# Closing engine blocks without GpSimd's drain, and barriers made of semaphores only

### What does this kernel compute?

```python
scores = x @ Wg + bg                       # 12544 tokens, 8 experts
topk_vals, topk_idx = jax.lax.top_k(scores, 2)
gates = softmax(topk_vals)
h = gelu(x @ W1[e] + b1[e])                # for the two experts of each token
expert_out = h @ W2[e] + b2[e]
out = sum over the two experts of gate * expert_out
```

### What was edited?

Each block is opened with a flag that leaves GpSimd's drain out of the block's close, and the barrier after the clearing of semaphores is made of semaphores alone, without the engines' drains. The clearing itself is not changed. The same edit of the block's opening stands in all seven places.

```diff
     def __exit__(self, *error):
         if error[0] is None:
             self.nc.clear_and_free_semaphores(self.held)
-            self.nc.all_engine_barrier()
+            self.nc.all_engine_barrier(sem_only=True)
...
-    with PhaseSemaphores(nc, "constants") as sem, nc.Block() as block:
+    with PhaseSemaphores(nc, "constants") as sem, nc.Block(no_gpsimd_drain=True) as block:
...
-        block = ctx.enter_context(nc.Block())
+        block = ctx.enter_context(nc.Block(no_gpsimd_drain=True))
```

### Where does the old version spend its time?

The page is one execution under the profiler, slowest core; times in us unless marked ns, Lnnn a source line. Parts: engine busy times, 40 slices in busy tenths (PEclk is TensorE's granted clock), DMA queues, the critical chain, the costliest instruction groups (busy, mean ns, idle before and its releaser), DMA issues. The chain is left out here.

```text
span 2133.0 us, 52256 instructions
## 1 busy us (share of the span) xinstructions
PE 1710.3 (80%) x16077; PEld 1186.6 (56%) x16077; DVE 1545.7 (72%) x4552; ACT 1423.4 (67%) x3231; POOL 1427.1 (67%) x1538
## 2 busy tenths in 40 slices
PE   6999999799999467777735878777874599999974
PEld 3555555588877345555522445444543477777753
DVE  4888888678887556656634888888875488888854
ACT  4777777588888445545504998899874377777750
POOL 3656556468888737767771588888877377767765
PEclk9999999799999689989956999999986799999985
DMA  6100000211111256656561111211101577777738
GB/s 117 25 0 0 0 0 1 85 62 46 45 45 48 90 150 182 177 160 181 163 245 31 36 61 58 89 60 50 55 29 39 192 233 231 232 228 227 232 116 360
DMA packets 162929, 233.72 MB, mean 110 GB/s; under 512 B 60033, under 2 KB 122742, under 8 KB 155279
## 3 DMA queue, kind: packets, MB, share of 16 engines
q1 hardware_dynamic: 134382, 170.16, 26.6%
q0 software_dynamic: 26880, 52.27, 7.3%
q10 hardware_dynamic: 1440, 8.59, 1.0%
HBM read 155.37 MB, written 79.23 MB: 110 GB/s over the span
## 5 line engine op out<-in xcount | busy, mean ns | idle before, releaser
L2603 POOL DMA_INDIRECT expert_out<-moe_yr,moe_to x448 | 495.4, 1106 | 256.7 <-DVE moe_yr L2582 134.9
L1154 POOL DMA_INDIRECT expert_rows<-d_row,d_pos x392 | 384.0, 980 | 105.2 <-issue 93.0
L2518 ACT ACTIVATE moe_ah<-moe_hps,moe_w 128x512 f32<-128x512 f32 (+1 forms) x336 | 230.4, 686 | 203.0 <-PE moe_hps L2468 200.3
L2559 DVE TENSOR_TENSOR moe_hl<-moe_ah,moe_hh 128x512 fp32r<-128x512 f32 (+1 forms) x336 | 235.8, 702 | 101.2 <-ACT moe_hh L2523 95.4
L1375 PE MATMUL scales_ptps<-ident,scales_pr 113*128 113x113 f32 x512 | 97.9, 291 | 104.0 <-DVE scales_sc L1483 53.3
L550 POOL TENSOR_TENSOR window_pr<-window_pr,window_rc 113x392 f32<-113x392 f32 x128 | 109.0, 852 | 106.6 <-DVE window_rc L494 106.6
L2466 PE MATMUL moe_hps<-moe_xh,moe_w 128*128 128x512 f32 (+1 forms) x336 | 138.7, 413 | 34.1 <-DMA moe_w<-moe_split 27.0
L1375 PEld LDWEIGHTS scales_ptps<-ident,scales_pr 113*128 113x128 f32 x512 | 59.8, 147 | 153.0 <-POOL scales_pr L1614 63.4
L2478 PE MATMUL moe_yps<-moe_hh,moe_w 128*128 128x512 f32 (+1 forms) x336 | 143.8, 428 | 0.9 <-DVE moe_hl L2559 0.9
L538 POOL TENSOR_TENSOR window_sc<-window_sc,window_mx 113x392 f32<-113x392 f32 x128 | 107.8, 842 | 50.3 <-DVE window_mx L468 49.4
L2454 PE MATMUL moe_xps<-ident,moe_xb 128*128 128x128 f32 x448 | 72.9, 287 | 83.8 <-DMA moe_xb<-expert_rows 83.7
(11 more groups left out here) (283 smaller groups left out, 5038.2 us busy)
## 6 DMA issues: line engine op xcount, KB each, us to landing
moe_w<-moe_split SPq DMA_DIRECT2D x56, 1026.5 KB
moe_xb<-expert_rows SPq DMA_DIRECT2D x112, 264.0 KB, 3.1
moe_w<-moe_split SPq DMA_DIRECT2D x56, 449.5 KB
c_yy<-expert_out SPq DMA_DIRECT2D x28, 448.0 KB, 7.1
final_yy<-expert_out SPq DMA_DIRECT2D x28, 448.0 KB, 8.0
expert_out<-moe_yr,moe_to POOLq DMA_INDIRECT x448
X<-in_x SPq DMA_DIRECT2D x32, 196.0 KB, 2.9
expert_rows<-d_row,d_pos POOLq DMA_INDIRECT x392
```

The lines of the kernel that those rows point to most:

```text
L1154: pool.indirect_dma_start(out=self.rows_dram, out_offset=bass.IndirectOffsetOnAxis(ap=self.pos[j][:, i, k:k + 1], axis=0), in_=self.row[j] ...
L2518: act.activation(ah[n % NH][0:P, :], hps[n % 3][0:P, :], func, bias=bias(b, k)[0:P]).then_inc(h_done, 1)
L2559: dve.tensor_tensor(hl[n % NH][0:P, :], ah[n % NH][0:P, :], hh[n % NH][0:P, :].bitcast(F32), ALU.subtract).then_inc(hl_done, 1)
L2603: pool.indirect_dma_start(out=y_dram, out_offset=bass.IndirectOffsetOnAxis(ap=to[j][:, t:t + 1], axis=0), in_=yr[j][:, t, :], in_offset=No ...
```

### How long did it take before?

| | |
|---|---|
| median of three runs | 2140.55 us (2139.96 to 2142.81) |
| the profiled execution | 2134.75 us, span 2133.0 us |
| TensorE, VectorE, ScalarE, GpSimd busy | 80%, 72%, 67%, 67% |
| first dispatch phase's block closes | 750.3 us |
| second dispatch phase's block closes | 1670.7 us |
| expert phases' blocks close | 1083.6 us, 2077.5 us |

### What was expected?

The prediction took GpSimd's closing drain to leave 11.9 us bare at two dispatch boundaries, likelier than not inherited by the clearing's drain: 2140.55 - 1.6 gives about 2139 us. It predicted 2138.5 us, range 2126 to 2142.

### What happened to the run time?

The edit saved 0.53% of the run time.

| | before | after |
|---|---|---|
| median, timed on the same chip | 2141.68 us (4 runs) | 2129.49 us (4 runs) |
| the profiled execution, span | 2133.0 us | 2128.0 us |
| first dispatch phase: SyncE arrives, first load of the next phase | 744.2, 752.10 us | 748.5, 750.45 us |
| second dispatch phase: the same | 1664.5, 1672.39 us | 1663.8, 1665.97 us |

The kernel became faster: ratio 0.9947, 95% interval 0.9929 to 0.9964. By the medians that is 12.2 us.

The account below looks back on a forecast made before the run.

Parts of the forecast that it names:

- Where the gap lies and how long it is: At the closes of the two dispatch phases, GpSimd's drain leaves 5.9 and 6.0 us bare, 11.9 us in all.
- The likeliest case: At both dispatch closes the clearing's own drain inherits the gap; only 1.6 us is gained, about 2139 us.
- the other case: The length belongs to a drain queued behind unfinished scatters; the gain is about 12 us, to 2128.5 us.
- The reason given for the case that came: A drain queued behind unfinished scatters is long; one started after the last row landed costs about 0.7 us.
- The strongest way to slower: Remaining drain, begun at 744.5 us, needs roughly 8 us afresh, 2.4 us later at both boundaries; near 2145 us; slower 0.05.
- The small terms: Drains and barrier hops around the 11.9 us gap: 1.4 us taken off, 0.8 + 0.8 us added.
- two drains of 0.7 us: After the two dispatch phases the remaining drain still costs about 0.7 us each, 1.4 us off the gain.
- barrier hops at the two long boundaries: Some 0.4 us of barrier hops saved at each dispatch close, 0.8 us in all.
- the second barriers: Barriers after the clearing: about 0.1 us of short drains saved at each of eight, 0.8 us.

### Why the prediction had the right range and the wrong case

- **The main cause.** Nearly all of the gain is the price of GpSimd's plain drain at the close of the two dispatch phases' blocks; plain means the drain of a block's close or of a drain call, as against the one that belongs to the clearing of the semaphores. Behind 196 scatters it ends 8.2 and 7.8 us after the last one, and 5.9 and 6.0 us of that lay bare after all other engines had arrived, with no DMA moving. From SyncE's arrival to the next phase's first load took 7.90 and 7.89 us before and 1.95 and 2.17 us after, 11.7 us in all. With the flag in these two blocks alone the kernel took 2128.5 us, ratio 0.9958 (0.9942 to 0.9975); the change as a whole took 2129.5 us, ratio 0.9947 (0.9929 to 0.9964). With these two drains put back into the changed kernel the ratio was 1.0005 (0.9990 to 1.0020). Why a plain drain of GpSimd costs this much is not shown.
- **Where the gap lies and how long it is: right.** The prediction read 5.9 and 6.0 us of bare drain at two boundaries from SyncE's drain, GpSimd's drain and an empty stretch between; leaving these drains out gave 5.95 and 5.72 us. It counted seven closes where eight are run, as the expert phase's code is used twice; no term used the seven.
- **The likeliest case: wrong.** It said that the drain which stays, ahead of the clearing of the semaphores, would inherit the wait, "a drain that waits for an engine to be idle should not care which line it stands on". That step put 2138.5 us in place of the other case's 2128.5, near the 2129.5 that came; a gain of over 0.2% had a chance of 0.40. The range of 2126 to 2142 us spans both cases, so that the time fell inside it says nothing for the step. The drains are of two kinds. The clearing's took 0.18 and 0.15 us some 3 us after the last scatter. A plain one put right ahead of it took 8.23 and 7.73 us, and the kernel was slower than before, ratio 1.0036 (1.0017 to 1.0055). The line does not matter, as the prediction said; the kind does.
- **The reason given for the case that came: wrong too.** The prediction named a drain queued behind unfinished scatters, which would take about 0.7 us if it began after the last row had landed. With GpSimd made to wait for all rows first, the plain drain began at the landing and still took 8.23 and 7.73 us; that kernel was slower than before, ratio 1.0031 (1.0012 to 1.0049).
- **The strongest way to slower** needed the 8 us paid afresh from a later start. With a plain drain put there it came, as the ratio of 1.0036 shows, but the clearing's own drain took only 0.18 and 0.15 us.
- **The small terms: luck.** The sum for the case that came has a gain of 12.1 us, and the closes gave 13.3 in the trace, but its terms are off and cancel in part. It took off 1.4 us for two drains of 0.7 us, and none of that length came. It left out the expert phases' closes, whose drains it had read, and they gave about 0.8 us each. It added 0.8 us for barrier hops at the two long boundaries, and no run shows these: the 2.0 and 1.9 us from the end of GpSimd's drain to the next load became 1.95 and 2.17 us from SyncE's arrival. And it added 0.8 us for the second barriers; these alone gave a ratio of 1.0006 (0.9991 to 1.0021), too small to see.
- **What a drain's recorded span covers.** The Trainium skill, page "Perfetto Trace Analysis", section "Sequencer-only Instruction (DRAIN, etc)", has the recorded span begin when the instruction's semaphores are satisfied. The trace agrees: the drain behind GpSimd's waits began at 744.7 us, with the last row landed, and showed 8.23 us. So these microseconds were the drain's own, and no semaphore explains them. The span does hold a wait for GpSimd's own earlier work: in the kernel before it began at 735.0 us and the last scatter at 740.95.

### What carries over to other kernels?

Where a phase ends with GpSimd's drain and another engine already waits for the semaphores of the same DMAs, measure from that engine's arrival to the next phase's first work: that stretch, not the drain's 15 us, is the most that leaving the drain out can give. Here it was 7.9 us at each close, and about 2 us of it stayed. Before assuming that a later drain will inherit the wait, look at whether it is the same kind of instruction, and at what it costs behind the same work. Two boundaries of 6 us were worth 0.5% here; what the other closes and all the barriers gave could not be seen in the times.

### What did the runs show of the hardware that was not expected?

- The price of GpSimd's plain drain did not depend on whether the DMAs were under way. It was 8.226 to 8.228 us in the first dispatch phase and 7.726 to 7.730 us in the second, in two kernels where it began only after the last row had landed; in the kernel before, where rows were still landing, it ended 8.2 and 7.8 us after the last scatter. Behind four scatters since another drain it ended 1.6 us after the last. Behind the clearing, GpSimd's drain in the second barrier took 0.04 us, also where no long drain had run.
- In the first dispatch phase of the kernel after, TensorE's granted clock stayed at 1.2 GHz until about 421 us; in the kernel before, it rose to 2.4 GHz between 412 and 414 us and was still there at 424. TensorE had been just as busy (20.2 us of 29). The phase took 3.1 us longer, which is part of why the two profiled executions differ by 5.0 us where their closes give 13.3. The removed drains come over 300 us later, but the split goes with them: from 391 to 420 us the clock was 0.50 in the three profiles of kernels with the flag on the two dispatch blocks and 0.61 to 0.65 in four of kernels without it. A fifth kernel without it, with every block's drain kept and another added, had 0.51. So no effect of the change is shown, and none is ruled out; each kernel has one profile.
